# State-space scans: the product of step and input on VectorE, block by block, in place of GpSimd's pairs

### Which function is being tuned?

```python
proj = xc @ xproj_w.T
dt = proj[..., :DT_RANK]
Bm = proj[..., DT_RANK:DT_RANK + D_STATE]
Cm = proj[..., DT_RANK + D_STATE:]
delta = jax.nn.softplus(dt @ dt_w.T + dt_b)
A = -jnp.exp(A_log)
deltaA = jnp.exp(jnp.einsum('bld,dn->bldn', delta, A))
deltaBu = jnp.einsum('bld,bln->bldn', delta * xc, Bm)   # delta * xc is "du"

def step(h, inp):
    dA, dBu, c = inp
    h = dA * h + dBu
    y = jnp.einsum('bdn,bn->bd', h, c)
    return (h, y)
```

### Which lines change?

GpSimd's `step_input`, one product for two blocks (128x904), is taken out of its program. VectorE gets a `step_input` for one block (128x452), one slot behind each of the four step sums, at slots 51, 55, 59 and 63, after the scan of that slot. `du_done` counts four to a half instead of two, and `input_terms` for the first state of a half waits for the two blocks it reads.

```diff
     STEP = [50 + 4 * m for m in range(IB)]
+    DU = [i + 1 for i in STEP]
...
                         if n == 0 and hf.fronts:
-                            pool.wait_ge(s["du_done"], 2 * (hf.fronts - 1) + j // 2 + 1)
+                            pool.wait_ge(s["du_done"], IB * (hf.fronts - 1) + j + 2)
...
-                    def step_input(hf, j):
-                        f = 1 - hf.d
-                        pool.wait_ge(s["step_done"], IB * hf.fronts + j + 2)
-                        pool.wait_ge(s["xc_done"], IB * (hf.fronts + 1))
-                        nc.gpsimd.tensor_tensor(du[f][:, j:j + 2, :], step[f][:, j:j + 2, :], xc[f][:, j:j + 2, :], ALU.mult)\
-                            .then_inc(s["du_done"], 1)
...
-                            if n == S - 3 and hf.front:
-                                step_input(hf, 0)
                             if n == S - 1:
                                 if hf.after:
                                     input_terms(halves[k + 1], 0, 0)
-                                if hf.front:
-                                    step_input(hf, 2)
                                 if hf.after:
                                     input_terms(halves[k + 1], 0, 2)
...
                     if fronts:
-                        pool.wait_ge(s["du_done"], 2 * fronts)
+                        pool.wait_ge(s["du_done"], IB * fronts)
...
+                    def step_input(hf, m):
+
+                        f = 1 - hf.d
+                        dve.wait_ge(s["step_done"], IB * hf.fronts + m + 1)
+                        dve.wait_ge(s["xc_done"], IB * (hf.fronts + 1))
+                        nc.vector.tensor_tensor(du[f][:, m, :], step[f][:, m, :], xc[f][:, m, :], ALU.mult)\
+                            .then_inc(s["du_done"], 1)
...
                                                            in1=step[f][:, m, :], op0=ALU.max, op1=ALU.add).then_inc(s["step_done"], 1)
+                        if i in DU:
+                            step_input(hf, DU.index(i))
```

### What did one profiled run look like?

The page is one execution under the profiler, slowest core; times in us unless marked ns, Lnnn a source line. Parts: engine busy times, 40 slices in busy tenths (PEclk is TensorE's granted clock), DMA queues, the critical chain, the costliest instruction groups (busy, mean ns, idle before and its releaser), DMA issues. The chain is left out here.

```text
span 5561.2 us, 62022 instructions
## 1 busy us (share of the span) xinstructions
PE 4827.3 (87%) x21176; PEld 3177.5 (57%) x21176; DVE 3584.5 (64%) x7051; ACT 2141.5 (39%) x3994; POOL 2356.2 (42%) x1446
## 2 busy tenths in 40 slices
PE   7998899468887878888877998969978999999999
PEld 4555477323333333333334556944448999999998
DVE  3664322348898989899884332138847778778785
ACT  2554111035556555555551232336622232222321
POOL 2442400449999989999990000002212122121221
PEclk8998999679999989989988998979989999999999
DMA  2002133212222212222220003720010000000000
GB/s 71 1 1 99 63 114 115 88 41 69 70 70 68 71 63 69 68 71 71 67 68 16 0 6 143 275 92 1 1 80 3 3 4 4 3 4 4 3 4 4
DMA packets 153640, 287.53 MB, mean 52 GB/s; under 512 B 24473, under 2 KB 135568, under 8 KB 144750
## 3 DMA queue, kind: packets, MB, share of 16 engines
q1 hardware_dynamic: 145758, 264.90, 14.3%
q0 software_dynamic: 6656, 14.04, 0.8%
q10 hardware_dynamic: 912, 4.63, 0.2%
HBM read 252.86 MB, written 33.42 MB: 51 GB/s over the span
## 5 line engine op out<-in xcount | busy, mean ns | idle before, releaser
L1548 PE MATMUL ssm_ps<-ssm_hc,net_ident 128*128 128x452 f32 x2048 | 962.8, 598 | 186.1 <-DVE ssm_hc L1781 103.5
L1711 POOL TENSOR_TENSOR ssm_dBu<-ssm_du,ssm_bc 128x904 f32<-128x904 f32 x512 | 1066.2, 2107 | 13.8 <-DMA ssm_bc<-ssm_rows 11.4
L1637 ACT ACTIVATE ssm_ps<-ssm_step,ssm_decay 128x448 f32<-128x448 f32 x1024 | 647.5, 636 | 664.1 <-DVE ssm_ps L1771 433.8
L1548 PEld LDWEIGHTS ssm_ps<-ssm_hc,net_ident 128*128 128x128 f32 x2048 | 393.2, 204 | 724.6 <-issue 348.4
L3151 POOL TENSOR_TENSOR peer_hot_cols<-peer_hot_cols,peer_codesT 128x512 f32<-128x512 f32 (+1 forms) x240 | 292.7, 1220 | 1121.7 <-DVE peer_hot_cols L3167 1121.7
L1771 DVE TENSOR_TENSOR_SCAN ssm_ps<-ssm_ps,ssm_dBu 128x452 f32<-128x452 f32 x512 | 565.1, 1104 | 128.2 <-ACT ssm_ps L1637 44.6
L1771 DVE TENSOR_TENSOR_SCAN ssm_hs<-ssm_ps,ssm_dBu 128x452 f32<-128x452 f32 x512 | 551.6, 1077 | 62.8 <-ACT ssm_ps L1637 37.3
L1720 POOL TENSOR_TENSOR ssm_hc<-ssm_hs,ssm_bc 128x904 f32<-128x904 f32 x256 | 539.2, 2106 | 76.1 <-DVE ssm_hs L1771 75.8
L3076 PEld LDWEIGHTS peer_ps<-peer_hot_cols,peer_hot_rows 128*128 128x128 f32 x3616 | 436.5, 192 | 29.2 <-DVE peer_hot_rows L3164 28.0
L3076 PE MATMUL peer_ps<-peer_hot_cols,peer_hot_rows 128*128 128x64 f32 x3616 | 428.8, 273 | 23.2 <-DVE peer_hot_rows L3164 23.2
L3061 PE MATMUL peer_ps<-peer_xn,peer_down 128*128 128x226 f32 x2048 | 444.7, 362 | 3.4 <-PEq L73 3.4
(11 more groups left out here) (423 smaller groups left out, 7922.3 us busy)
## 6 DMA issues: line engine op xcount, KB each, us to landing
ssm_bc<-ssm_rows SPq DMA_DIRECT2D x256, 452.0 KB, 3.5
ex_w<-in_l_ffn_w SPq DMA_DIRECT2D x64, 1024.0 KB, 6.5
moe_w_gu<-in_moe_gate_up SPq DMA_DIRECT2D x16, 704.0 KB
slots_in<-rt_zeros SPq DMA_DIRECT2D x17, 640.0 KB, 8.6
moe_rows_in<-slots_in SPq DMA_DIRECT2D x16, 512.0 KB
slots_out<-xp_rows_out SPq DMA_DIRECT2D x16, 512.0 KB
moe_w_dn<-in_moe_down SPq DMA_DIRECT2D x16, 384.0 KB
peer_down<-in_peer_down_t SPq DMA_DIRECT2D x1, 4096.0 KB, 17.8
```

Source lines behind the costliest of these rows:

```text
L1548: nc.tensor.matmul(Y_BANK[j][:, 0:GT], c["ident"][:, :], hc[:, q % 2, j, :], start=False, stop=(n == S - 1))\
L1637: nc.scalar.activation(rows(dA(i % 2))[:, :, lo:lo + N - 1], rows(step[hf.d][:, j, :])[:, :, lo:lo + N - 1], ACT.Exp, scale=decay[hf.d][:, ...
L1711: nc.gpsimd.tensor_tensor(dBu[:, q % 2, j:j + 2, :], du[hf.d][:, j:j + 2, :], bc[:, q % RING, 0:1, :].to_broadcast([P, 2, GT]), ALU.mult). ...
```

### How fast was the old version?

| | |
|---|---|
| time, median of 3 | 5565.87 us (5565.35 to 5566.91) |
| the profiled execution | 5562.88 us, span 5561.2 us |
| the scans with their first front (1160 to 2860 us of the span) | 1700 us |
| busy in that stretch: VectorE, GpSimd, TensorE, ScalarE | 1489.8, 1583.4, 1392.5, 943.5 us |
| granted TensorE clock in that stretch | 0.92 of full speed |

### What was predicted before the run?

No single engine was taken to limit the scans throughout: VectorE mostly, GpSimd near each half's end. Joints gaining 0 to 8 us and exposed du pairs about 3 us summed to about 6 us gained: 5560 us, range 5546 to 5577.

### Faster or slower?

New time over old: 1.0038, so close to no change.

The changed kernel took 5585.03 us (median of 8, 5582.88 to 5590.3) beside 5565.57 us before, a ratio of 1.0038 with a 95% interval of 1.0027 to 1.0049: slower by about 20 us. The prediction was 5560 us, with a range up to 5577 and a chance of 0.23 for slower.

The account below looks back on a forecast made before the run.

Parts of the forecast that it names:

- the price of the new operation: In the scans, VectorE's 64 added products of 128x452: 0.60 us by nearest relatives, 2.4 us a half, 36 us in all.
- the way to the other side: SBUF-only product beside busy GpSimd takes 0.8 to 0.9 us, joints lose time, about 5577 us; chance of slower 0.23.
- The ceiling of the relief: Of 67 us of GpSimd work taken away, at most 42 us can come back, 2.8 us at each of 15 joints.
- The joint between two halves: From the fourth step sum to the next half's scan of block 2: gains 0 to 0.5 us, 0 to 8 in all.
- Which engine is the slower: Inside the scans VectorE is the slower while both engines' per-state work runs; GpSimd falls behind only near a half's end.

### Why was the prediction wrong?

The prediction said: no change to speak of (5560 us), because the relief of GpSimd and the extra work of VectorE cancel. Measured: 5585.03 us, slower by 0.38% (0.27 to 0.49%).

**The main cause.** VectorE sets the pace of these scans, and the product cost it 1.087 us a piece instead of the 0.60 us reckoned. 60 products beside the scans took 65.2 us; alone they take 0.63 us, 37.7 us in all; the other 27.5 us are time in which a product with both operands in SBUF stood behind a GpSimd product that was running. Relief gave back 35.2 us: the idle time of VectorE ahead of its scans fell from 191.0 to 155.8 us. 65.2 less 35.2 is 30 us, less some 0.1 us of overlap between neighbouring instructions for each product, 24 us; the scan stage grew by 23.6 us. Without the 27.5 us the same sum would be some 4 us on the good side, about where the prediction put it; that is arithmetic, and no run shows it. That the hold is a cause and not only company was shown by giving the product one operand from PSUM, in the same slot: every product took 0.63 us, GpSimd's were as quick as in the kernel before, and the stage was 20.6 us shorter (the kernel 14 us, 5571.06 us), although that form had to wait about 10 us longer behind the scans ahead of it.

**The step that failed** is the price of the new operation: "Its nearest relatives take 0.60 us". Those relatives read one operand from PSUM (the product of the states of blocks 2 and 3 with C). The relative that reads SBUF alone stood in the same rows at 861 ns for 512 elements, and the prediction used it, but only as the way to the other side, at 0.8 to 0.9 us and 5577 us. The way was right and its size was short. The 861 ns is a mean of unlike cases. Of the group's 224 products of 128x512, the trace of before has 165 with no GpSimd product running, at 0.68 to 0.69 us, and 59 that started inside one, at 1.53 or 1.54 us, for instance:

```profile
4192.61 1.95 POOL L3151 TENSOR_TENSOR peer_hot_cols<-peer_hot_cols,peer_codesT 128x512 f32<-128x512 f32 x1 [81.59 <-DVE peer_hot_cols L3167]
4193.57 1.54 DVE L3167 TENSOR_TENSOR peer_hot_cols<-peer_ramp,peer_codesT 128x512 f32<-128x512 f32 x1
```

So the hold could be read before the change was made. What a product pays is not a factor on its length but the rest of the GpSimd product that it meets: it ended 0.48 or 0.49 us behind the end of that one, and so the first of each half paid 1.4 us more than its own 0.63, and the second and third 0.2 us each.

The Trainium skill ("SBUF — State Buffer", section "Who interferes with whom") says it in so many words: "A DVE instruction with two SBUF inputs contends with a GpSimd instruction that reads SBUF". By the table "Summary: rules for kernel authors" of the same page, the second one to issue is held until the first has finished. The trace agrees: a product that started at 1717.47 beside a GpSimd product that ended at 1719.05 was over at 1719.53, and a GpSimd pair issued while it ran took 4.54 us in place of 4.16. With one operand in PSUM neither waited (0.63 us and 2104 ns), and the first section named says of a DVE instruction with at most one SBUF input that it does not contend with GpSimd.

**The ceiling of the relief** was given as 42 us, from the waits of VectorE that the profile puts down to dBu. Leaving the product out on both engines made the kernel 54 us faster than before (5511.95 us), so the ceiling was too low: the idle time ahead of the scans fell by 47.5 us. For the waits put down to dBu it was about right: 57.3 us of them to the end of the scans (the 53.1 us stopped at 2830 us), of which 41.4 us went. But part of what came back was idle time put down to ScalarE (81.9 us before, 73.4 us then). A wait is booked on the releaser that came last, so what the relief of an engine returns can't be read from its own line alone.

**The joint between two halves** was added up well: where one half's scans end and the next half's begin, the prediction summed the last scan, the fourth product and dBu. Forecast from the end of the fourth step sum to the scan of block 2: 3.8 us; measured 1737.48 to 1741.53, 4.05 us. But the sum took the place of the fourth product as given and did not ask what it costs. It sits behind the last scan of the half. Put ahead of that scan, by itself, it made the kernel 10 us faster than the changed one (5574.95 us), and the wait of 0.77 to 1.06 us that 14 of the 15 joints had for dBu was gone. With all four products put ahead of their scans the kernel took 5564.47 us, the time of the kernel before within the measurement: 12.1 us less in the products, and the late `du` mended. So the loss had two parts: the standing behind GpSimd, 27.5 us, and the late fourth product, 10 to 12 us. In one sum: the products' own 37.7 us, plus 27.5 us of standing, less about 6 us of overlap, less the 47.5 us of idle time that the relief could return, plus the 12.3 us of it that did not come back, is 24 us.

**Which engine is the slower** was read rightly. GpSimd, 4.2 us lighter in each half, gained nothing for itself: it stood 68.4 us waiting for `du`, 4.9 us at a time at 14 joints, before the first dBu of the next half.

What stays open: a run with the products ahead of the scans and also free of GpSimd would show whether the change can win at all. It wasn't tried, and no form that makes `du` was faster than the kernel before; the operand in PSUM also changes the values of `du`, so it shows the cause and is no way to build the kernel.

### What carries over to other kernels?

Before moving a product from GpSimd to VectorE, look where its operands lie: with both in SBUF and GpSimd busy nearly all the time, price it at the rest of the GpSimd instruction that it meets plus, here, about half a microsecond, for VectorE pays that on its own path. Before taking the price from a group's mean, look whether the group holds two lengths, as the 861 ns did. Moving one such product out of the way here only handed the wait to the next one, so compare the sums of the durations and of the idle time over a period, not single places. And when an engine makes the first input of the next stage, put that instruction ahead of any other work that may wait: here one scan of 1.1 us in front of it cost 10 us over 15 joints.

### What did the runs show of the hardware?

- VectorE's product of 128x452 fp32 with both operands in SBUF took 0.63 us alone and beside an idle GpSimd, and up to 2.10 us in the changed kernel when it started inside a GpSimd product of 2.1 us (2.5 us in four halves of the kernel with all four products moved, where it started within 0.1 us of the start of one). In each of these cases it ended 0.48 or 0.49 us behind the end of the GpSimd product. With one operand in PSUM it took 628 to 630 ns in all 60 cases, 45 of them started during a GpSimd product.
- The hold works both ways: GpSimd's product of 2.10 us took 2.47 to 2.50 us in the changed kernel when it started during a VectorE product with both operands in SBUF.
- In the kernel with only the first product moved, the lengths of the four products were 0.91, 1.89, 0.83 and 0.63 us in place of 2.06, 0.82, 0.83 and 0.63: shifted in time, nearly the same in sum.
- The same hold stood in another stage of the kernel before: a VectorE product of 128x512 fp32 with both operands in SBUF took 0.68 to 0.69 us with no GpSimd product running and 1.53 or 1.54 us when it started inside one of 1.95 or 1.96 us.
- With a wait on the scan ahead of it, a VectorE product started 1.23 us behind the start of that scan of 1.10 us, and 1.01 us behind it without the wait.
